# Negated row maxima that reach the attention logits through spare rows of the queries

## What was changed

The picker matmuls, their matrix, and the late transpose and copy of the maxima are gone. The transposed maxima go by two DMAs of 24 partitions each from `nmT` into row 6 of the first three groups of eight of each half of the queries; the keys have ones there. A seventh spread DMA of each batch writes zeros to row 6 of the queries before the maxima are taken. The maxima of a batch are computed two slots sooner. The transpose of `nm_part` moves from slot 5 to slot 3, behind the transposes of `o_norm` and under the same pair of semaphore counts, and the copy to `nmT` moves ahead of the copy to `onT`. GpSimd's instructions keep their order.

```diff
-MISC = (("hT", (3,)), ("QK", (3,)), ("OT", (-1,)), ("onT", (-1,)), ("Wo", (-1,)), ("nmT", (1,)), ("xnT", (-3,)), ("VL", (3, -3)))
+MISC = (("hT", (3,)), ("QK", (3,)), ("OT", (-1,)), ("on", (1, -1)), ("Wo", (-1,)), ("xnT", (-3,)), ("VL", (3, -3)))
...
-            pick_sum = sa("pick_sum", [P, HH])
-            picker = sa("picker", [P, HH, P], BF16)
+            flat = sa("flat", [P, 2, S], BF16)
...
+                    def lines_of_max(q, c):
+                        bm, cm = batch(q, c, 1)
+                        if live(bm, cm):
+                            sp.wait_ge(nmT_done, nth(bm, cm, 1, 1))
+                            settled(sp)
+                            for f in range(2):
+                                lines = slice(HALF * f + NPROD, HALF * f + NPROD + 3 * DH, DH)
+                                sp.dma_start(qks[lines, cm, :, 0], nmT[HALF * f:HALF * f + 3 * HH, cm % 2]).then_inc(nm_spread[cm], 16)
...
+                        if not live(b, cc):
+                            lines_of_max(q, c)
                         if live(b, cc):
 
                             if has_prior(b, cc, 4):
                                 sp.wait_ge(st_done, nth(b, cc, 8, -24))
                                 settled(sp)
 
-                            if isinstance(q, int) and 4 * q + c in (-3, -1):
-                                sp.wait_ge(zero_done, 2 if 4 * q + c == -3 else 3)
+                            if on(q, c, -3):
+                                sp.wait_ge(zero_done, 3)
+                                sp.wait_ge(flat_done, 2)
+                                for f in range(2):
+                                    lines = slice(HALF * f + NPROD, HALF * f + NPROD + 3 * DH, DH)
+                                    for n in range(NB4):
+                                        sp.dma_start(qks[lines, n, :, 1], flat[0:3 * HH, 1]).then_inc(ones_in, 16)
+                            sp.dma_start(qks[NPROD::DH, cc, :, 0], flat[:, 0]).then_inc(spread[cc], 16)
...
                                     newest = max(qpart, kpart)
+                                    if newest == 1:
+                                        lines_of_max(q, c)
                                     sp.wait_ge((part0_done, part1_done, part2_done)[newest], nth(b, cc, 1, 1))
                                     settled(sp)
...
                             pool.wait_ge(max_done, nth(bm, cm, 8, 8))
                             if has_prior(bm, cm, 1):
-                                pool.wait_ge(misc_full, add(misc_use(*batch(q, c, -1), "nmT"), 1))
+                                pool.wait_ge(misc_full, add(misc_use(*batch(q, c, -1), "on"), 1))
                             settled(pool)
...
+                        if live(b1, c1) or live(bm, cm):
+                            act.wait_ge(misc_full, add(misc_use(q, c, "on"), 1))
+                        if live(bm, cm):
+                            if has_prior(bm, cm, 2):
+                                pb, pc = batch(bm, cm, -2)
+                                act.wait_ge(nm_spread[pc], add(32 * pb, 32))
+                            nc.scalar.copy(nmT[:, cm % 2], misc[:, S:S + S // 2].bitcast(BF16)).then_inc(nmT_done, 1)
+                            if not live(b1, c1):
+                                act.wait_ge(nmT_done, nth(bm, cm, 1, 1))
+                                act.sem_inc(misc_free, 1)
                         if live(b1, c1):
-                            act.wait_ge(misc_full, add(misc_use(q, c, "onT"), 1))
                             nc.scalar.copy(onT[:], misc[:, 0:S]).then_inc(misc_free, 1)
...
-                        if live(bm, cm):
-                            act.wait_ge(misc_full, add(misc_use(q, c, "nmT"), 1))
-                            nc.scalar.copy(nmT[:, cm % 2], misc[:, 0:S // 2].bitcast(BF16)).then_inc(misc_free, 1)
...
-                    dve.wait_ge(consts, 5)
-                    lines = ident[:].rearrange("p (f n) -> p f n", f=2)[:, :, 0:3 * HH]
-                    dve.tensor_reduce(out=pick_sum[:], in_=lines.rearrange("p f (a i) -> p i f a", i=HH), axis=AX.XY, op=ALU.add
-                                      ).then_inc(picker_done, 1)
-                    dve.wait_ge(picker_done, 1)
-                    dve.tensor_copy(picker[:], pick_sum[:].rearrange("p (i a) -> p i a", a=1).broadcast_to([P, HH, P])
-                                    ).then_inc(picker_done, 1)
+                    dve.memset(flat[:, 0], 0.0).then_inc(flat_done, 1)
+                    dve.memset(flat[:, 1], 1.0).then_inc(flat_done, 1)
...
-                        b, cc = batch(q, c, 1 if u < 4 else 2)
+                        b, cc = batch(q, c, 1 if u < 2 else 2)
                         if not live(b, cc):
                             return
-                        uu = (u + 4) % 8
+                        uu = (u + 6) % 8
                         t, pair = uu // 4, uu % 4 * 2
...
-                        b, cc = batch(q, c, 1 if u < 4 else 2)
+                        b, cc = batch(q, c, 1 if u < 2 else 2)
                         if live(q, c):
                             s2, kt, hs = heads(u)
                             if u == 0:
-                                pe.wait_ge(misc_free, add(misc_use(*batch(q, c, -1), "nmT"), 1))
+                                if on(q, c, 0):
+                                    pe.wait_ge(ones_in, 32 * NB4)
+                                pe.wait_ge(nm_spread[c], add(32 * q, 32))
                             if u >= 2 or has_prior(q, c, 1):
                                 pe.wait_ge(exp_done, nth(q, c, 8, u - 1))
                             for n in range(2):
                                 for g in (n, 2 + n):
                                     f, i = hs[g]
                                     rows = slice(HALF * f, HALF * (f + 1))
-                                    nc.tensor.matmul(ps_st[u % 2][:, g], ks[rows, c, i, kt * P:(kt + 1) * P],
-                                                     qs[rows, c, i, :], start=True, stop=False)
-                                for g in (n, 2 + n):
-                                    f, i = hs[g]
-                                    rows = slice(HALF * f, HALF * (f + 1))
-                                    last = nc.tensor.matmul(ps_st[u % 2][:, g], picker[rows, i], nmT[rows, c % 2],
-                                                            start=False, stop=True)
+                                    last = nc.tensor.matmul(ps_st[u % 2][:, g], ks[rows, c, i, kt * P:(kt + 1) * P],
+                                                            qs[rows, c, i, :], start=True, stop=True)
                             last.then_inc(st_done, 1)
                         if live(b, cc):
-                            uu = (u + 4) % 8
+                            uu = (u + 6) % 8
                             t, pair = uu // 4, uu % 4 * 2
                             if uu == 0:
-                                pe.wait_ge(spread[cc], add(16 * NPROD * b, 16 * NPROD))
+                                pe.wait_ge(spread[cc], add(16 * (NPROD + 1) * b, 16 * (NPROD + 1)))
                             if uu or has_prior(b, cc, 1):
                                 pe.wait_ge(max_done, nth(b, cc, 8, uu))
...
-                            if u == 5 and live(bm, cm):
-                                if on(q, c, -1):
-                                    pe.wait_ge(consts, 7)
-                                pe.wait_ge(nm2_done, nth(bm, cm, 1, 1))
-                                free(q, c, "nmT")
-                                settled(pe)
-                                for t in range(ST):
-                                    last = nc.tensor.transpose(misc[:, t * P // 2:(t + 1) * P // 2].bitcast(BF16),
-                                                               nm_part[:, t].rearrange("p f n -> p (f n)"), identb[:])
-                                last.then_inc(misc_full, 1)
...
-                            if u == 3 and live(b1, c1):
-                                free(q, c, "onT")
-                                for t in range(ST):
-                                    last = nc.tensor.transpose(misc[:, t * P:(t + 1) * P], o_norm[:, t], ident[:])
+                            if u == 3 and (live(b1, c1) or live(bm, cm)):
+                                free(q, c, "on")
+                                if live(b1, c1):
+                                    for t in range(ST):
+                                        last = nc.tensor.transpose(misc[:, t * P:(t + 1) * P], o_norm[:, t], ident[:])
+                                if live(bm, cm):
+                                    if on(q, c, -1):
+                                        pe.wait_ge(consts, 7)
+                                    pe.wait_ge(nm2_done, nth(bm, cm, 1, 1))
+                                    settled(pe)
+                                    for t in range(ST):
```

(9 more changed lines are left out.)

## The program it belongs to

```python
h = layernorm(x) + positional_encoding
q = (h @ Wq + bq).reshape(32, 256, 16, 8)      # k and v alike
scores = einsum('bshd,bthd->bhst', q, k) / sqrt(8)
attn = softmax(scores, axis=-1)
y = h + einsum('bhst,bthd->bshd', attn, v).reshape(32, 256, 128) @ Wo + bo
x = x + layernorm(layernorm(y) * gamma + beta)
x = x + layernorm(expert_choice_ffn(layernorm(x)))   # 8 experts, the top 64 tokens each
```

## Baseline

| | us |
|---|---|
| median of 3 runs (range) | 1026.24 (1025.31 to 1028.86) |
| the profiled execution, its span | 1025.26, 1023.5 |
| first stage, roughly | 40 to 560 of the span |
| busy in the stretch 140 to 340: PE, DVE, ACT, POOL | 199.80, 179.94, 169.16, 146.90 |
| granted TensorE clock in that stretch (share of full speed) | 1.00 |
| the four matmuls L806 of one slot together, in the timeline | 0.39 |
| `nm` reduction L683, mean of one (256 of them) | 1.220 |
| exponentials L517, mean of one (256 of them) | 1.023 |
| a spread DMA into `qks`, issue to landing (192 of them) | 2.4 |

### Its profile

One profiled execution on the slowest core, in us unless ns is written; L12 is line 12 of the kernel. 1 busy time (PEld: TensorE's weight loads), 2 busy tenths in 40 slices (PEclk: granted clock), 3 DMA queues, 4 the chain that ended last, 5 costly groups with the idle time before them and its releaser, 6 DMA issues. The chain is left out here.

```text
span 1023.5 us, 27865 instructions
## 1 busy us (share of the span) xinstructions
PE 934.0 (91%) x9758; PEld 625.7 (61%) x9758; DVE 725.4 (71%) x1697; ACT 597.9 (58%) x1068; POOL 485.3 (47%) x1014
## 2 busy tenths in 40 slices
PE   1589999999999999999997389999999899999995
PEld 1245555555555555555543258887888788878885
DVE  5458989898898898898897478548454744484433
ACT  1348888888888888888875284236223633263312
POOL 5525777777777777777644334017000700061006
PEclk9999999999999999999998599999999999999998
DMA  1323332332322322344421120002100210011002
GB/s 44 88 78 100 104 97 74 90 86 73 97 77 77 103 77 77 98 115 124 112 66 48 35 74 1 1 12 63 52 1 12 64 53 1 12 53 43 1 2 62
DMA packets 92952, 62.62 MB, mean 61 GB/s; under 512 B 7744, under 2 KB 90816, under 8 KB 92864
## 3 DMA queue, kind: packets, MB, share of 16 engines
q1 hardware_dynamic: 85040, 54.81, 19.2%
q10 hardware_dynamic: 7824, 6.63, 2.2%
HBM read 23.66 MB, written 12.58 MB: 35 GB/s over the span
## 5 line engine op out<-in xcount | busy, mean ns | idle before, releaser
L683 DVE TENSOR_REDUCE nm<-ps_s 128x4 f32<-128x1024 f32 x256 | 312.4, 1220 | 59.6 <-PE ps_s L806 56.3
L517 ACT ACTIVATE probs<-ps_st 128x1024 f32<-128x1024 f32 x256 | 261.8, 1023 | 24.5 <-PE ps_st L793 22.7
L1181 ACT ACTIVATE silu<-ps_g 128x512 f32<-128x512 f32 x128 | 76.6, 599 | 185.9 <-PE ps_g L1368 185.6
L1293 DVE TENSOR_TENSOR hid<-silu,ps_u 128x512 f32<-128x512 f32 x128 | 87.7, 687 | 129.6 <-PE ps_u L1368 124.9
L821 PE MATMUL ps_av<-probs,vst 128*32 128x256 f32 x2048 | 164.5, 393 | 1.7 <-ACT o_aug L539 1.3
L788 PE MATMUL ps_st<-qks 64*128 64x256 bf16 x1024 | 129.4, 276 | 0.0
L1100 POOL TENSOR_TENSOR xn_lo<-xn_rows,xn_hi 128x256 fp32r<-128x256 f32 x32 | 24.1, 759 | 220.2 <-ACT xn_hi L1156 220.2
L793 PE MATMUL ps_st<-nmT,picker 64*128 64x256 bf16 x1024 | 126.6, 271 | 0.0
L1380 PE MATMUL ps_d<-wd_sb,hid 128*64 128x128 f32 x2048 | 115.3, 273 | 2.2 <-DVE hid L1293 2.2
L1380 PEld LDWEIGHTS ps_d<-wd_sb,hid 128*64 128x64 f32 x2048 | 111.5, 137 | 7.5 <-issue 5.6
L806 PE MATMUL ps_s<-qks 64*128 64x256 bf16 x1024 | 101.8, 278 | 15.2 <-DVE nm L683 13.6
(11 more groups left out here) (176 smaller groups left out, 1814.8 us busy)
## 6 DMA issues: line engine op xcount, KB each, us to landing
qks<-qk_part SPq DMA_DIRECT2D x192, 128.0 KB, 2.4
x_in<-x SPq DMA_DIRECT2D x32, 128.0 KB, 2.2
x_res<-x SPq DMA_DIRECT2D x32, 128.0 KB, 2.3
x_scratch<-x SPq DMA_DIRECT2D x32, 128.0 KB, 1.9
xn_scratch<-xn SPq DMA_DIRECT2D x32, 128.0 KB, 1.7
xn_rows<-xn_scratch SPq DMA_DIRECT2D x32, 128.0 KB, 2.2
x_rows<-x_scratch SPq DMA_DIRECT2D x32, 128.0 KB, 2.2
out<-res SPq DMA_DIRECT2D x32, 128.0 KB, 1.9
```

The source lines that it names most:

```text
L517: nc.scalar.activation(probs[:, u % 4], ps_st[u % 2][:], ACT.Exp, scale=SCALE).then_inc(exp_done, 1)
L683: dve.tensor_reduce(out=heads2[:, :, pair:pair + 2], in_=ps_s[:], axis=AX.X, op=ALU.max, negate=True).then_inc(max_done, 1)
L1181: nc.scalar.activation(silu[:, n % 2], ps_g[n % 2][:], ACT.Silu).then_inc(silu_done, 1)
L1293: dve.tensor_tensor(out=hid[:, e % NBH, it], in0=silu[:, n % 2], in1=ps_u[n % 2][:], op=ALU.mult).then_inc(hid_done, 1)
```

## Timing with the edit

The edit cost 6.0% of the run time.

The changed kernel takes 1088.53 us (median of 4 runs, 1086.78 to 1090.24) against 1026.58 us of before (4 runs, 1025.31 to 1028.86). The ratio is 1.0601, 95% interval 1.0573 to 1.0628: slower by 62 us. The profiled execution has a span of 1087.8 us, 64.3 us more than before.

| | before | after | difference |
|---|---|---|---|
| span's start to the first `ps_st` matmul | 60.6 | 65.2 | +4.6 |
| first to last `ps_st` matmul (32 batches) | 496.1 | 549.5 | +53.4 |
| last `ps_st` matmul to the end | 466.8 | 473.1 | +6.3 |

What follows compares the result with a forecast made beforehand. The prediction took TensorE to bound the first stage, with the new wait closing a loop of 17.2 us a step against 15.57. 1.65 us more in some 29 steps, 48 us, on the 1026.58 us before gave 1073 us, range 1046 to 1088.

Steps and rivals of the forecast that it cites:

- The direction and the mechanism: First stage, slot 3: TensorE, in order, stands still about 2 us for GpSimd's split; slower by over 0.3%, chance 0.85.
- The rival: New spread and small DMAs cost the time; the prediction had them off the path, landing well before the next step; no chance given.
- The loop: First stage: projection to transposes done 6.4 + 0.3 us, then slots 4 to half of 1 about 10.5; 17.2 against 15.57 us.
- The forecast of 1.65 us more a step: The loop's added length in some 29 first-stage steps that have both a projection and maxima: 48 us.
- The clock: TensorE in the first stage was taken as at the full granted clock; no term for a change of it.
- The saving: Dropped picker matmuls free 1.8 us of TensorE a step; 0.8 us gets through, a 14.75 us step if nothing new is awaited.
- the 1.72 us that were estimated: Floor of a first-stage slot: one reduction 1.23 us, logits matmuls 0.39 us, handing over about 0.1 us.
- The strongest way to the other side: Split early enough for slot 3, only the saving counts: 0.8 us in 31 steps, 1001 us; faster by over 0.3%, chance 0.12.

## Review

### Why the prediction was wrong in size

**The direction and the mechanism.** The prediction was 1073 us, range 1046 to 1088, slower with a chance of 0.85; the time is 1088.5 us, half a microsecond above the range. The main cause of the loss is the one forecast: the transposes of the split maxima stand in slot 3, where TensorE, in order, has to wait for GpSimd. GpSimd splits them only behind `qk_rest` (what the first bf16 part leaves of the queries and keys, which hangs on their projection in slot 1) and a reciprocal root. The page of the changed kernel has 50.7 us of idle TensorE ended by GpSimd's split. With GpSimd's order alone changed, so that the split comes first, the changed kernel took 1022.4 us instead of 1088.5. With the schedule alone and no new transfer the kernel took 1111.4 us, and with the transfer alone and the old schedule 1013.3 us. The rival, that the new DMAs cost the time, is out by all three.

**The loop.** The projection of one step, the wait for the split, and the slots up to the next projection form a loop that sets the length of a step. The prediction had 17.2 us for it: 6.7 us from the projection of slot 1 to the end of the transposes, 10.5 us from slot 4 back to the projection. The trace of the changed kernel has 6.64 us (329.78 to 336.42) and 10.23 us, together 16.87, against 15.57 before. The first term was right; the second was taken 0.3 us too long. The forecast of 1.65 us more a step (1.63 by its own two numbers) was 1.30 in fact, for steps at the full clock. It was counted in 29 steps, 48 us. With the gap filled, so that the clock stays up, the part from the first to the last logits matmul is 34 us longer than before (530.5 us against 496.1), which is 25 steps of 16.92 us instead of 15.57; the steps at both ends of the stage are shorter. So this term was some 14 us too large.

**The clock: the step that failed.** The prediction put the price of the clock at nothing, without a reason: no term of it let TensorE's clock move. Before, the clock was 1.00 from 60 to 540 us. The prediction says that TensorE "stands still in slot 3 for about 2 us" and prices only the standing still. In the changed kernel many of these gaps (1.75 us in the trace) are followed by a short stretch at 0.51 of full speed, as at 178.5 to 181.9 us, and the mean in 140 to 540 is 0.94. Six idle matmuls in the gap, whose results are overwritten and which take away no wait, brought the clock back to 1.00 and the time from 1088.5 to 1069.1 us. So the clock costs 19.4 us. Without it the time would have been 4 us from the forecast, but that nearness is partly luck: the loop was forecast 14 us too large, and the start and the end of the kernel, for which the forecast had nothing, are 9 us longer than before in that run. The lighter load of TensorE is not the reason: with the picker matmuls gone and no gap (the other GpSimd order, and the transfer alone) the clock in 140 to 540 is 1.00, and with the picker matmuls kept and the gap there (the schedule alone) it is 0.96. The Trainium skill, "TensorE: Matmul & The Clock Gate", section "HAM oscillation — how this bites in real kernels", tells of a loop whose waits let the clock fall again and again, and advises to keep the work together. The trace agrees, with gaps of 1.75 us, smaller than those of that page's case.

**The saving.** The prediction gave the picker matmuls 1.8 us of TensorE a step and let 0.8 us of it through, down to a step of 14.75 us. The first number holds (0.23 us a slot). The second was too high: without the wait the step is 15.26 us in the kernel with the other GpSimd order, 0.3 us less than before, and 15.2 us in the one with the transfer alone. In the former VectorE is busy 361.89 of 400 us, and its reductions and TensorE's logits take turns: slots 4 to 6 are at the 1.72 us that were estimated, but slot 7, filled by TensorE's own matmuls, takes 2.20 us, and slot 3 takes 2.14 us: VectorE comes to it sooner than before and then has to wait 0.41 us for a root of GpSimd. The strongest way to the other side, 1001 us if the split ran early enough, is answered by that kernel as well: it took 1022.4 us.

**Smaller parts, left out of the forecast.** The first logits matmul comes 4.6 us later. The trace shows two reductions more ahead of it, and a pair of reduction and logits takes 1.93 us there, so two of them make 3.9 us. The runs bear it out: with the schedule alone this matmul starts at 65.2 us, with the transfer alone at 60.2, and before at 60.6. The part behind the last logits matmul is 6.3 us longer; the kernel with the other GpSimd order has the same 6.3 us (473.1 us, from 547.6 to 1020.7, against 466.8), the one with the transfer alone 0.9 us. So it goes with the moved maxima. In the expert stage, whose code is the same in all of them, the former has a stretch of lower clock (0.66 on average from 812 to 822 us), and the latter has none (1.00 from 700 to 1000 us). Ahead of that stretch TensorE stands still twice, for 2.31 and 1.85 us, in which the trace shows nothing that it waits for; in the latter it does so once there, for 1.80 us. Why these stops differ was not settled.

**What the parts cost.** Of the 62 us some 34 are the loop (less what the picker matmuls saved), 19 the clock and 9 the start and the end of the kernel, by the run with the gap filled. Taking the wait away by GpSimd's order alone moves the time by 66 us: 19 us of that the clock, 47 us the loop, or 1.6 us (16.87 - 15.26) in each of some 29 steps.

### What to carry to other kernels

Before work is moved to an earlier place on an in-order engine, read for every operand when its last producer comes to it in its own order, not when its data are there: the maxima were ready 4 us before GpSimd turned to them. A new wait in TensorE, busy all the time until then, costs more than its length when the trace shows the clock falling behind it; a run with the gap filled gives the price, here 19.4 us. And make the parts of a combined change separately: here the transfer alone was worth 13 us, and the earlier maxima, meant to serve it, cost 75 us on top of it (1088.5 us against 1013.3), almost six times as much.

### What was not expected of the hardware

Gaps of 1.75 us in TensorE's work, once in a step of about 17 us, were enough for its clock to fall to the lower level in some steps and not in others of the same execution: between 440 and 526 us of the span the clock is 1.00 and the steps take 16.8 to 16.9 us in a row, while around 178 and 195 us every step is hit. The gap alone does not tell the two apart: ahead of the fall at 178.5 us TensorE was busy for 1.97 of 4 us, and from 333.3 to 337.3 us for 2.10 of 4, without a fall. With 1.50 us of idle matmuls in the gap and 0.34 us of wait left, no step between 122.6 and 545.6 us was hit. An idle fp32 matmul of 128 columns against an fp32 matrix of 128 x 128 shows as two passes, and 13 of them took 3.0 us, 0.23 us each. The two small DMAs of 24 rows a batch, issued at the end of slot 5 in the kernel with the transfer alone, made TensorE wait 0.2 us in 400 us.
